# Four edge passes of a graph network: seat loads by pairs of visits, target terms in their own step, no additions between gathers, relations on row groups

## The edit

VectorE loads the eight words of two visits' seats at once, a visit ahead, behind the weighing; the source additions take their slots from these, with no loads and no wait of their own. In the second softmax pass TensorE spreads the target terms of a visit in that visit's own step, not one step earlier. GpSimd's additions between gathers are gone, and so are the gathers that hold filling alone (five in each pass). The relation matrices are kept as 32 rows per head, and each head's product runs on its own 32 rows; the copies out of PSUM go by head.

```diff
+LAST = -(-(E - (NG - 1) * GE) // P)
...
-def slots_of(eng, res, u):
-
-    ap = res["seat"][0:1, :].rearrange("p (v k) -> p v k", k=4)[:, bass.ds(u - (SPAN - 1), SPAN), 0]
-    got = eng.bass.values_load_multi_w_load_instructions(
-        ap, engines=only(eng), skip_runtime_bounds_check_because="plan_visits writes every word of the table in its range")[1]
-    return [within(eng, x, SLOTS - 1) for x in got]
-
-
-def due_of(eng, res, u):
-    return at_least_one(eng, words(eng, res, 0, u * 4 + 1, 1)[0], NGP)
+def pair_of_seats(eng, res, u):
+
+    got = words(eng, res, 0, u * 4, 8)
+    return [(within(eng, got[n], SLOTS - 1), got[n + 1], within(eng, got[n + 2], SLOTS - 1), within(eng, got[n + 3], NT - 1)) for n in (0, 4)]
...
-def fetch(nc, pool, res, rows, table, width, idx_r, idx_in, rows_in, rows_ready, used, slot_free, pause, paused):
-
-    if pause is not None:
-        nc.gpsimd.memset(pause, 0.0).then_inc(paused, 1)
+def fetch(nc, pool, res, rows, table, width, idx_r, idx_in, rows_in, rows_ready, used, slot_free):
 
     visits = []
 
     def body(j, k, it):
+        if isinstance(j, int) and j >= NG:
+            return
         if k % HALF == 0:
             pool.wait_ge(idx_in[k // HALF], it * 16 + 16)
         elif k % HALF == HALF - 1 and known(j + 1, SLOTS):
...
         elif known(j, SLOTS):
             pool.wait_ge(used, at_least_one(pool, visits[k % HALF - 1], NV))
         pool.sem_inc(slot_free, 1)
-        for g in range(G):
+        for g in range(LAST if isinstance(j, int) and j == NG - 1 else G):
             pool.indirect_dma_start(rows[:, k, g * width:(g + 1) * width], None, table,
                                     bass.IndirectOffsetOnAxis(ap=idx_r[:, k, g:g + 1], axis=0)).then_inc(rows_in[k], 16)
             if g == 0 and k % HALF == 0 and known(j + HALF, SLOTS):
                 early = max(SLOTS - 1 - j, 0) if isinstance(j, int) else 0
                 visits[:] = [None] * early + list(words(pool, res, 3, j + 1 - SLOTS + early, HALF - early))
-            if pause is not None:
-                pool.wait_ge(paused, j * G + (g + 1))
-                nc.gpsimd.tensor_tensor(pause, pause, pause, ALU.add).then_inc(paused, 1)
             if g == G - 2 and known(j, 1):
                 pool.wait_ge(rows_in[(k - 1) % SLOTS], it * 64 + (64 if k else 0))
                 pool.sem_inc(rows_ready, 1)
     groups(pool, body)
-    pool.wait_ge(rows_in[SLOTS - 1], NGP // SLOTS * 64)
-    pool.sem_inc(rows_ready, 1)
-
-
-
-
-def softmax_pass(nc, name, c, dram, res, table, idx, width, dot, acc, q, hist=None, spare=None, pauses=True):
+    pool.wait_ge(rows_in[(NG - 1) % SLOTS], (NG - 1) // SLOTS * 64 + LAST * 16)
+    pool.sem_inc(rows_ready, NGP - NG + 1)
...
-                    to_square, to_spread, last, ninth = (wide_at(i, k, it, d) for d in (3 if dot else 2, 1, -1, -9))
-                    if isinstance(i, int) and i < 0:
+                    to_square, to_spread, last, ninth = (wide_at(i, k, it, d) for d in (3 if dot else 2, 1 if dot else 0, -1, -9))
+                    if dot and isinstance(i, int) and i < 0:
                         blocks[:] = [block_of(pe, res, 0)] * SPAN
                     elif to_spread and k % SPAN == 0:
-                        blocks[:] = next_blocks(pe, res, i + 1)
+                        blocks[:] = next_blocks(pe, res, i + 1 if dot else i)
...
-                def add_source(w, u):
-                    slots, due = slots_of(dve, res, u), due_of(dve, res, u)
-                    dve.wait_ge(rows_ready, due)
+                def add_source(w, slots):
                     dve.wait_ge(prod_done, w + 1)
...
+                seen = []
+
                 def body(i, k, it):
                     now, eighth, tenth = (wide_at(i, k, it, d) for d in (0, -8, -10))
                     turned, ended, raised, capped = (span_at(i, k, it, step) for step in range(4))
-                    slot, due, slot8, block10 = seats(dve, res, 0, i, 0 if now else 2)
+                    if k == 0:
+                        seen[:] = pair_of_seats(dve, res, i)
+                    if k % SPAN == SPAN - 1:
+                        slots = [seat[0] for seat in seen]
+                    slot, due, slot8, block10 = seen[k % SPAN]
+
+                    def look_ahead():
+                        seen[:] = (seen if k % SPAN == 1 else []) + pair_of_seats(dve, res, i + 1)
+                    loads = k % 2 and k < WIDE - 1
+                    if loads and not eighth:
+                        look_ahead()
                     if tenth:
...
                     if now:
-                        dve.wait_ge(rows_ready, due)
+                        dve.wait_ge(rows_ready, at_least_one(dve, due, NGP))
                     if dot and now:
                         make_pick(now)
                         multiply_q(now, slot)
                     if eighth:
                         weigh(eighth, slot8)
+                    if loads and eighth:
+                        look_ahead()
...
-                        add_source(w, u)
+                        add_source(w, slots)
...
-        rel = p.sb("rel", [P, 2, R, D])
-        pri = p.sb("pri", [P, 4, R])
+        rel = p.sb("rel", [P, 2, R, 32])
+        pri = p.sb("pri", [P, R])
...
-        ps_rel = [p.ps(f"ps_rel{j}", [P, 4, D]) for j in range(4)]
+        ps_rel = [p.ps(f"ps_rel{hh}", [P, 2, R, 32]) for hh in range(4)]
...
                     for i in range(2):
-                        for half in range(2):
-                            mm = nc.tensor.matmul(ps_rel[2 * i + half][:], kv_t[:, s, i, :], rel[:, i, 4 * half:4 * half + 4, :],
-                                                  start=True, stop=True)
-                    mm.then_inc(rel_made, 1)
+                        for hh in range(4):
+                            head = slice(32 * hh, 32 * hh + 32)
+                            nc.tensor.matmul(ps_rel[hh][:, i], kv_t[head, s, i, :], rel[head, i], start=True, stop=True).then_inc(rel_made, 1)
...
-                    act.wait_ge(rel_made, t + 1)
-                    for half in range(2):
-                        ins = nc.scalar.activation(out[:, s, 4 * half:4 * half + 4, 1, :], ps_rel[2 + half][:], ACT.Copy)
+                    act.wait_ge(rel_made, (t + 1) * 8)
+                    for hh in (2, 3):
+                        ins = nc.scalar.activation(out[:, s, :, :, 32 * hh:32 * hh + 32], ps_rel[hh][:].rearrange("p i r f -> p r i f"), ACT.Copy)
...
-                    for half in range(2):
-                        ins = nc.vector.tensor_copy(out[:, s, 4 * half:4 * half + 4, 0, :], ps_rel[half][:])
+                    for hh in (0, 1):
+                        ins = nc.vector.tensor_copy(out[:, s, :, :, 32 * hh:32 * hh + 32], ps_rel[hh][:].rearrange("p i r f -> p r i f"))
```

More of the change, by code:

```diff
@@ L98 @@
 SLOTS = 14
-PAUSE = 56
 HALF = SLOTS // 2
@@ L476, in fetch, with softmax_pass @@
     groups(pool, body)
-    pool.wait_ge(rows_in[SLOTS - 1], NGP // SLOTS * 64)
-    pool.sem_inc(rows_ready, 1)
-def softmax_pass(nc, name, c, dram, res, table, idx, width, dot, acc, q, hist=None, spare=None, pauses=True):
+    pool.wait_ge(rows_in[(NG - 1) % SLOTS], (NG - 1) // SLOTS * 64 + LAST * 16)
+    pool.sem_inc(rows_ready, NGP - NG + 1)
+def softmax_pass(nc, name, c, dram, res, table, idx, width, dot, acc, q, hist=None, spare=None):
     heads, hd, hw, aw = 4, 32, 33, 132
@@ L489, in softmax_pass @@
         idx_r = p.sb("idx_r", [P, SLOTS, G], I32)
-        pause, paused = (p.sb("pause", [P, PAUSE])[:], p.sem("paused")) if pauses else (None, None)
         feat_r = p.sb("feat_r", [5, 3, 2, GE], BF16)
@@ L549, in _ @@
             def _(pool):
-                fetch(nc, pool, res, rows, table, width, idx_r, idx_in, rows_in, rows_ready, wv_done, slot_free, pause, paused)
+                fetch(nc, pool, res, rows, table, width, idx_r, idx_in, rows_in, rows_ready, wv_done, slot_free)
             @block.tensor
@@ L1007, in _ @@
             def _(pool):
-                fetch(nc, pool, res, rows, table, aw, idx_r, idx_in, rows_in, rows_ready, sum_done, slot_free, None, None)
+                fetch(nc, pool, res, rows, table, aw, idx_r, idx_in, rows_in, rows_ready, sum_done, slot_free)
             @block.tensor
@@ L1090, in _ @@
             def _(pool):
-                fetch(nc, pool, res, rows, table, width, idx_r, idx_in, rows_in, rows_ready, wv_done, slot_free, None, None)
+                fetch(nc, pool, res, rows, table, width, idx_r, idx_in, rows_in, rows_ready, wv_done, slot_free)
             @block.tensor
@@ L1326, in typed_tables @@
         ps_kv, ps_qp = p.ps("ps_kv", [P, 2, 256]), p.ps("ps_qp", [P, 2, 256])
-        ps_rel = [p.ps(f"ps_rel{j}", [P, 4, D]) for j in range(4)]
-        loaded, zeroed, scaled, rel_in, steps, kv_made, kv_copied, rel_made, rel_k, rel_v, q_taken, pre_taken = (
-            p.sem(n) for n in ("loaded", "zeroed", "scaled", "rel_in", "steps", "kv_made", "kv_copied", "rel_made",
```

(26 more changed lines are left out.)

## What the kernel has to compute

```python
# layer 0: typed attention; a relation matrix per head and edge type
for r in range(R):                       # R = 8, H = 4, D = 32
    sel = (etype == r)[:, None, None].astype(x.dtype)
    kw = kw + sel * jnp.einsum('ehd,hdf->ehf', k_e, rel_att[:, r])
    msg = msg + sel * jnp.einsum('ehd,hdf->ehf', v_e, rel_msg[:, r])
a = (kw * q_e).sum(-1) * pri / sqrt_d
att = softmax_by_target(a)               # segment_max, exp, segment_sum
agg = jax.ops.segment_sum(msg * att[..., None], dst, num_segments=n)
...
# layer 1: graph attention
alpha = jax.nn.leaky_relu(a_src[src] + a_dst[dst], NEG_SLOPE)
att = softmax_by_target(alpha)
out = jax.ops.segment_sum(xh[src] * att[:, :, None], dst, num_segments=n)
...
# layer 2: sum of source rows; layer 3: attention with clipped logits
```

## Where the time went without the edit

| | |
|---|---|
| median of 3 runs | 9613.92 us (9610.93 to 9617.96) |
| profiled execution, time / span | 9596.42 us / 9594.7 us |
| TensorE matmul busy | 6387.0 us (67%) |
| VectorE busy | 5242.8 us (55%) |
| ScalarE busy | 2538.4 us (26%) |
| GpSimd busy | 6714.0 us (70%) |
| mean granted TensorE clock | 0.663 of full speed |

### One profiled run, no edit

How to read it: one execution, slowest core, us unless ns; L and a number is a source line. 1 busy time by engine, 2 the same in 40 slices (tenths; PEclk the granted TensorE clock), 3 DMA queues, 4 the chain that set the end, 5 groups by cost and what they waited for, 6 DMA issues and landing times. The chain is left out here.

```text
span 9594.7 us, 160825 instructions
## 1 busy us (share of the span) xinstructions
PE 6387.0 (67%) x38290; PEld 5129.4 (53%) x38291; DVE 5242.8 (55%) x13802; ACT 2538.4 (26%) x6808; POOL 6714.0 (70%) x7976
## 2 busy tenths in 40 slices
PE   4977777777756776767765444444445777777777
PEld 3756666666635555555554433333333556665554
DVE  4257777777766666666666322222222566666666
ACT  1333434344344444444443300000001211111111
POOL 0157777777638888888887477777775577777773
PEclk9977777777775555555555655555555687778788
DMA  3333333333312222222221122222222333333332
GB/s 106 153 110 104 100 100 99 99 99 99 96 43 47 47 47 47 47 48 47 47 47 45 46 53 53 53 53 53 53 53 45 93 107 107 106 106 106 106 106 70
DMA packets 379649, 731.23 MB, mean 76 GB/s; under 512 B 169771, under 2 KB 219234, under 8 KB 373127
## 3 DMA queue, kind: packets, MB, share of 16 engines
q0 software_dynamic: 251264, 621.88, 24.7%
q1 hardware_dynamic: 100762, 97.56, 3.1%
q10 hardware_dynamic: 27500, 10.39, 0.4%
HBM read 652.50 MB, written 76.88 MB: 76 GB/s over the span
## 5 line engine op out<-in xcount | busy, mean ns | idle before, releaser
L465 POOL DMA_INDIRECT edges_rows<-kv_typed,edges_idx_r x1568 | 1509.8, 963 | 630.6 <-issue 454.0
L465 POOL DMA_INDIRECT edges_rows<-conv_rows,edges_idx_r x1568 | 1494.5, 953 | 542.2 <-issue 465.6
L465 POOL DMA_INDIRECT edges_rows<-kv_rows,edges_idx_r x1568 | 1485.7, 948 | 508.5 <-issue 410.0
L465 POOL DMA_INDIRECT edges_rows<-gat_rows,edges_idx_r x1568 | 1548.2, 987 | 268.9 <-issue 263.0
L629 PE MATMUL edges_ps_sum<-edges_wv,edges_pick 128*128 128x132 f32 x7040 | 1622.0, 401 | 6.3 <-DVE sums L829 6.3
L1025 PE MATMUL edges_ps_sum<-edges_rows,edges_pick 128*128 x3520 | 877.8, 431 | 1121.8 <-POOLq L475 1056.3
L629 PEld LDWEIGHTS edges_ps_sum<-edges_wv,edges_pick 128*128 128x128 f32 x7040 | 1385.7, 289 | 226.9 <-issue 220.7
L1025 PEld LDWEIGHTS edges_ps_sum<-edges_rows,edges_pick 128*128 128x128 f32 x3520 | 766.4, 323 | 1233.2 <-issue 1233.2
L1122 PE MATMUL edges_ps_q<-q,edges_pick_t 128*128 x3520 | 658.6, 345 | 500.1 <-DVE edges_prod L1185 498.1
L1045 DVE TENSOR_TENSOR sums<-sums,edges_ps_sum 128x129 f32 x440 | 127.7, 290 | 1574.4 <-PE edges_ps_sum L1025 1574.4
L814 DVE TENSOR_TENSOR edges_wv<-edges_rows,edges_wv 128x512 f32<-128x512 f32 x880 | 613.2, 697 | 626.9 <-POOLq L475 353.8
(11 more groups left out here) (345 smaller groups left out, 11222.8 us busy)
## 6 DMA issues: line engine op xcount, KB each, us to landing
kv_typed<-l0pre_out SPq DMA_DIRECT2D x49, 1024.0 KB
edges_rows<-kv_typed,edges_idx_r POOLq DMA_INDIRECT x1568
edges_rows<-gat_rows,edges_idx_r POOLq DMA_INDIRECT x1568
edges_rows<-conv_rows,edges_idx_r POOLq DMA_INDIRECT x1568
edges_rows<-kv_rows,edges_idx_r POOLq DMA_INDIRECT x1568
edges_feat_r<-visit_features ACTq DMA_DIRECT2D x660, 10.0 KB
kv_rows<-l3pre_kv SPq DMA_DIRECT2D x7, 896.0 KB
edges_flag_r<-visit_flags ACTq DMA_DIRECT2D x220, 16.0 KB
```

The lines of the kernel that those rows point to most:

```text
L465: pool.indirect_dma_start(rows[:, k, g * width:(g + 1) * width], None, table, bass.IndirectOffsetOnAxis(ap=idx_r[:, k, g:g + 1], axis=0)). ...
```

## Measured

The edit saved 5.8% of the run time.

The kernel takes 9062.35 us (median of three runs, 9051.07 to 9063.62) where it took 9613.92 us: the ratio is 0.9422, with a 95% interval of 0.9401 to 0.9444. The profiled execution has a span of 9049.3 us, 545.4 us less than before.

What follows compares the result with a forecast made beforehand. The prediction took GpSimd's gathers and additions to set the second edge pass's pace. Savings of 280 + 90 + 80 + 12 = 462 us took 9614 to 9152 us; it predicted 9150 us, range 8980 to 9370.

Steps and rivals of the forecast that it cites:

- GpSimd as the pace of the second pass: Second edge pass: GpSimd's gathers and additions fill about all 2359 us; without additions the gathers need 1958 us, up to 400 us free.
- The second pass: Second edge pass: consumers come close behind GpSimd, so 4.7 us per visit in place of 5.4, about 280 us less.
- The first pass: First edge pass: VectorE's seat loading, moved behind the weighing, mostly hides; 90 us counted, of at most 177 us GpSimd idle time.
- The relation products: Relation matmuls on TensorE: from 3.6 to about 2.5 us per tile if four row groups overlap, 120 us; counted as 80 us.
- Five gathers fewer: Two later edge passes: five gathers fewer at 1.25 us each give 12 us.
- The feared slower end: Without additions GpSimd only fills its 14 slots sooner; TensorE and VectorE's loop takes 5.6 us per visit, about 9700 us; slower: 0.06.

## Looking back

### Why the prediction was right in its time, and where its terms were off

The forecast was 9150 us, between 8980 and 9370; 9062 us lies inside, 88 us below the middle. The main cause of the outcome is that GpSimd no longer adds between its gathers in the second pass. Leaving out the additions alone, in the kernel before, took it from 9610.59 to 9384.28 us, 226 us; putting them back into the changed kernel, which took 9062.35 us, made that 9392.87 us. The rest is 118 us of the same pass that needed two other parts together (the target terms spread a step later, and the new loads of table words), 98 us of the first pass, and 107 us of the stage that makes the tables of keys and values.

- GpSimd as the pace of the second pass, with the additions as the time to be saved: right. Before, its idle time ahead of the gathers of that pass was 268.9 us, 263.0 of it issue and none of it a wait for a slot. The time without additions had been worked out as 1958 us, from the first pass's gathers. Its own work and issue came to 1534.8 + 419.8 = 1954.6 us, but that they agree so closely is in part luck: with another 57 us of waits of at most 0.3 us each, the gathers took 2011.0 us from the first to the last, 1.29 us each and not 1.25.
- The second pass, forecast 280 us shorter because the loop of TensorE and VectorE would take over at 4.7 us per visit: this is the term that was mis-sized. (440 visits of 4.7 us are 2068 us, which is 291 us less than 2359, not 280.) The pass became 337 us shorter, and from first to last gather it takes 2011.0 / 440 = 4.57 us per visit, with GpSimd never waiting over 0.3 us for a slot. The loop did not take over. With the old loads of table words it did: the pass was 111 us longer, with 99.8 us of waits for slots. With the target terms a step early as well, as in the kernel before without its additions, it was 118 us longer, with 123.9 us of such waits. With the target terms alone a step early again the pass was 95 us longer, but the waits for slots grew by 17 us only and the gathers themselves by 36 us, for which no run shows the cause. So the two repairs were worth 118 us here, but only together and only behind the removal of the additions; with the additions in place they brought 4 us.
- The first pass, 90 us from the new loads of table words ("seats"): the size was right, 98 us between first gathers, and 96 us of it went when the old loads were put back. The mechanism was right only in part. The loads do not mostly hide: in 1800 us of that pass VectorE lost 226.8 us to issue ahead of the one-hots before, and in the changed kernel 81.7 us there and 100.4 us ahead of the fading. What ended is GpSimd's wait for the weighing to free a slot, 113.4 us before and 0.6 us after. That the loads now stand behind the weighing and no longer delay it is the reading that fits; place and number of the loads changed together, and no run separates them.
- The relation products, 80 us counted as an average between 120 if the row groups overlap and nothing if not: 107 us. The products went from 3.60 to 1.15 us per tile, 120 us over 49 tiles, and the stage became 107.5 us shorter. The page "TensorE: Matmul & The Clock Gate" of the Trainium skill, in "Measured speedup vs the span model", has 3.07 times as the speedup of four packed products of 32 rows; the trace agrees in size, with 3.60 / 1.15 = 3.1 times. Whether it is products of different row groups that run beside each other remains open: with both products of a head, which lie on the same rows, one behind the other the kernel took the same time, 0.943 of the kernel before on the same chip against 0.9422.
- Five gathers fewer, 12 us in the two later passes: off. Their gathers ended 5.4 and 5.3 us sooner after the first one, but with the node stages behind them the two stretches came out 0.7 us longer and 3.5 us shorter, 3 us together.
- The feared slower end, that a freed GpSimd would only fill its slots sooner and the loop run at 5.6 us per visit, did not come. With the additions left out and nothing else changed, so with the old loop, the second pass was 220 us shorter.

The forecast's sum of 462 us was 90 us short of the 552 us measured by medians. All but 7 us of that show in the profiled executions: the second pass gave 57 us more than forecast, the table stage 27 and the first pass 8, and the five gathers 9 less.

### What to carry to other kernels

Add up an engine's busy time and its fixed issue time over one stage and compare the sum with the stage: where they agree, as 2359 us of a pass whose gathers ran for 2357 us, and it waits for no other engine, that engine is the pace, and every instruction on it, however small, is on the path. A loop that stands close behind such a pace has to be shortened at each of its waits at once, since one repair alone may bring next to nothing: here 23 and 7 us apart, and 118 us together. Loads of table words cost VectorE time in both places here, ahead of the one-hots and behind the weighing. Try them behind the instruction that another engine waits for: in the first pass GpSimd's waits went with that move, though the number of loads changed along with their place.

### What the runs showed of the hardware

GpSimd's additions also lengthened some of VectorE's own instructions. In 1800 us of the second pass (groups of VectorE by line), the kernel before and then the same kernel without additions:

```profile
L914 DVE TENSOR_TENSOR edges_lo_hot<-iota_bf,edges_src_lo 128x512 bf16<-128x512 bf16 x338 | 254.8, 754 | 0.0
...
L823 DVE TENSOR_TENSOR sums<-sums,edges_fade 128x132 f32 x338 | 122.2, 361 | 0.0
L829 DVE TENSOR_TENSOR sums<-sums,edges_ps_sum 128x132 f32 x338 | 98.8, 292 | 35.2
```

```profile
L914 DVE TENSOR_TENSOR edges_lo_hot<-iota_bf,edges_src_lo 128x512 bf16<-128x512 bf16 x371 | 256.8, 692 | 0.0
...
L829 DVE TENSOR_TENSOR sums<-sums,edges_ps_sum 128x132 f32 x371 | 108.4, 292 | 38.6
L823 DVE TENSOR_TENSOR sums<-sums,edges_fade 128x132 f32 x371 | 106.7, 288 | 0.0
```

The same comparisons take 754 ns beside the additions and 692 ns without, and the fading of the sums 361 and 288 ns; both read two operands from SBUF. The addition of TensorE's sums, which reads one operand from PSUM, takes 292 ns in both kernels. GpSimd's additions lasted 326 ns on average. The Trainium skill's page "SBUF — State Buffer" ("SBUF: two separate sides") has VectorE with two SBUF inputs and a GpSimd instruction that reads SBUF exclude each other for the whole of an instruction; these means agree with it. It does not show in every such instruction: the weighing also reads two operands from SBUF, and its mean is 703 ns beside the additions and 699 ns without; why it is spared is not shown.

The order of products on different row groups mattered far less than expected: for eight products of 32 rows by 256 columns in each tile, VectorE's copies waited 0.11 us per tile longer when the two products on the same rows stood one behind the other. The Trainium skill's page "TensorE: Matmul & The Clock Gate" ("The mechanism") has weight loads overlap running products only where the row groups differ. Here such a difference costs no more than the 0.11 us: the eight products took about the same with the heads in turn and with the two of a head together.
